# A two-layer gated attention kernel: the order of its first steps, and of the first tile of its second phase

## The edit

Six moves; no operation is added or taken away.

- The sync engine issues the store of the first half of the queries between the stores of the keys and the gathers of the keys (`keys_in`), in every step.
- In step -1, `turn_maxima` stands ahead of a beat's maxima on TensorE instead of at the end of the beat.
- Three operations of `setup_magnitudes` that read loaded weights (two maxima, one absolute value, 128 x 1024 each) go from step 0, beat 8, to step -2, beat 9.
- `batch_scales(1)` goes from step 0, beat 15, to step 1, beat 9; the layers' parts W1, W1_LOWER and W2 from step 0, beat 15, and step 1, beats 2 and 5, to step 1, beats 0, 4 and 6.
- The first product of layer 1 waits for the parts W1 and W1_LOWER only, no longer for W2.
- At the start of the second phase, `high_x(0)` and `low_x(0)` stand ahead of `exp_c(0)` and `max_c(0)`.

```diff
@@ sync: keys(b) split
                 sp.dma_start(rows(k_dram[1]), KHL[:, 1]).then_inc(k_out, 16)
+
+            def keys_in(b):
+                if not here(b):
+                    return
                 sp.wait_ge(k_out, 32 * (b + 1))
...
                 queries_out(s + 2, 0)
+                keys_in(s + 2)
                 messages_out(s, 2)
@@ tensor
                     if b == 0 and u == 0:
-                        pe.wait_ge(w_set, PARTS_SET)
+                        pe.wait_ge(w_set, UNITS_SET + 8)
...
                 scores(s, k)
+                if s == -1 and k in TURNS:
+                    turn_maxima(s + 1, k - TURNS[0])
                 maxima(*maxima_at(s, k))
...
-                if k in TURNS:
+                if s >= 0 and k in TURNS:
                     turn_maxima(s + 1, k - TURNS[0])
@@ vector
-            def setup_magnitudes():
-                dve.wait_ge(setup_mm, MERGED)
+            def weight_magnitudes():
+                dve.wait_ge(w_loaded, 16 * len(WEIGHTS_IN))
                 nc.vector.tensor_reduce(TOPS[:, W1:W1 + 1], W1A, ...)
                 nc.vector.tensor_reduce(TOPS[:, W2:W2 + 1], W2T..., ...)
                 nc.vector.scalar_tensor_tensor(W1ABS[0], W1A, -1.0, W1A, ALU.mult, ALU.max).then_inc(w_set, 1)
+
+            def setup_magnitudes():
+                dve.wait_ge(setup_mm, MERGED)
                 for g in range(CH):
...
+                    elif s == -2 and k == 9:
+                        weight_magnitudes()
                     beat(s, k)
...
                     elif s == SETUP and k == 15:
                         layer_units()
                         batch_scales(0)
+                    elif s == SETUP + 1 and k == 0:
+                        layer_parts(W1)
+                    elif s == SETUP + 1 and k == 4:
+                        layer_parts(W1_LOWER)
+                    elif s == SETUP + 1 and k == 6:
+                        layer_parts(W2)
+                    elif s == SETUP + 1 and k == 9:
                         batch_scales(1)
-                        layer_parts(W1)
-                    elif s == SETUP + 1 and k == 2:
-                        layer_parts(W1_LOWER)
-                    elif s == SETUP + 1 and k == 5:
-                        layer_parts(W2)
@@ second phase, scalar
+            high_x(0)
             exp_c(0)
-            high_x(0)
@@ second phase, vector
-            max_c(0)
             low_x(0)
+            max_c(0)
```

More of the change, by code:

```diff
@@ L2008, in add_e @@
                 nc.vector.scalar_tensor_tensor(YD[:, c], pw[b][:], SC[:, t % 3, 2:3], SWD[:, c], ALU.mult, ALU.mult).then_inc(pw_read[b], 1)
+            low_x(0)
             max_c(0)
-            low_x(0)
             nc.vector.scalar_tensor_tensor(GID[:], UNIT[:, 0:1], 1.0 / X_SCALE, GATE[:, 2:3], ALU.mult, ALU.mult).then_inc(units, 1)
```

## The computation

```python
x = x + tanh(g_xattn[0]) * L0_xattn(layernorm(x), ctx, ...)  # see below
x = x + tanh(g_ffn[0])   * einsum('bsd,ed->bse', layernorm(x), identity)
x = x + tanh(g_xattn[1]) * linear_attention(layernorm(x), ctx, ctx)
x = x + tanh(g_ffn[1])   * quantized_swiglu_mlp(layernorm(x), ...)

# L0_xattn
q = conv1(x, to_q_w, to_q_b); k = conv1(source, to_k_w, to_k_b)
k = v = einsum('bdm,mk->bdk', k, proj_k)               # 1024 -> 128 landmarks
scores = einsum('bdhn,bdhk->bhnk', qh, kh) / 4         # 16 heads of 16
msg = softmax(scores) @ v
h = concat([x, conv1(msg, merge_w, merge_b)])
h = relu(batchnorm(conv1(h, mlp_w1, mlp_b1)))
return conv1(h, mlp_w2, mlp_b2)
```

## Where the time went without the edit

| what | value |
|---|---|
| time, median of 3 runs | 1255.64 us (1247.32 to 1256.09) |
| profiled execution: its own time / span of its profile | 1247.67 us / 1245.9 us |
| PE (TensorE matmul) busy | 1064.3 us, 85% |
| DVE (VectorE) busy | 895.9 us, 72% |
| ACT (ScalarE) busy | 562.6 us, 45% |
| POOL (GpSimd) busy | 325.5 us, 26% |
| mean granted TensorE clock | 0.928 of full speed |
| mean DMA rate | 122 GB/s |

### One profiled run, no edit

How to read it: one execution, slowest core, us unless ns; L and a number is a source line. 1 busy time by engine, 2 the same in 40 slices (tenths; PEclk the granted TensorE clock), 3 DMA queues, 4 the chain that set the end, 5 groups by cost and what they waited for, 6 DMA issues and landing times. The chain is left out here.

```text
span 1245.9 us, 16428 instructions
## 1 busy us (share of the span) xinstructions
PE 1064.3 (85%) x5888; PEld 548.3 (44%) x5888; DVE 895.9 (72%) x1706; ACT 562.6 (45%) x814; POOL 325.5 (26%) x280
## 2 busy tenths in 40 slices
PE   5448778999999999969694767999999999999955
PEld 3314443444445453423231334555555555555532
DVE  6776688798988886665624526788778888888862
ACT  2015235455555554637451315544444445445541
POOL 3100013333333331232322302222222232333221
PEclk9669688999999998979897978999999999999988
DMA  6553436567585836545434341121211222111000
GB/s 205 165 160 117 123 114 183 167 201 235 183 239 147 256 103 147 159 134 175 148 115 117 120 147 67 58 79 68 68 68 68 70 82 87 69 68 68 35 18 34
DMA packets 77424, 151.56 MB, mean 122 GB/s; under 512 B 28768, under 2 KB 33504, under 8 KB 76320
## 3 DMA queue, kind: packets, MB, share of 16 engines
q1 hardware_dynamic: 63120, 95.73, 24.9%
q10 hardware_dynamic: 8352, 33.56, 8.1%
q0 software_dynamic: 5872, 21.24, 5.6%
HBM read 106.45 MB, written 44.04 MB: 121 GB/s over the span
## 5 line engine op out<-in xcount | busy, mean ns | idle before, releaser
L1095 DVE TENSOR_REDUCE NMAX<-pm 128x4 f32<-128x512 f32 x256 | 164.1, 683 | 85.4 <-PE pm L415 84.8
L743 ACT ACTIVATE PT<-ps,SCALE 128x512 f32<-128x512 f32 x256 | 161.1, 680 | 111.0 <-PE ps L415 108.9
L1557 PE MATMUL t_pa<-IT,t_XT 128*128 128x512 f16 x768 | 173.9, 383 | 6.1 <-DVE t_XT L1903 6.1
L415 PE MATMUL pm<-WU,IT 128*128 128x256 f16 x512 | 89.5, 293 | 49.5 <-DVE NMAX L1095 27.1
L415 PE MATMUL pw<-INV,W1MP 128*128 128x512 f16 x256 | 90.4, 394 | 30.8 <-DVE MSG L1126 30.8
L1557 PEld LDWEIGHTS t_pa<-IT,t_XT 128*128 128x128 f16 x768 | 75.8, 99 | 92.1 <-ACT t_XT L1714 6.5
L1814 POOL TENSOR_TENSOR t_RSTD<-t_VE,t_MHALF 128x1 f32<-128x1 f32 x46 | 32.2, 700 | 321.5 <-DVE t_VE L1858 321.5
L415 PE MATMUL pw<-XW,W1P 128*128 128x512 f16 x384 | 96.8, 389 | 3.2 <-DVE XR L1143 2.3
L1727 ACT ACTIVATE t_XBF<-t_XB,t_NMR,t_RSTD 128x1024 bf16<-128x1024 f32 x16 | 19.9, 1241 | 169.5 <-DVE t_NMR L1862 169.5
L415 PE MATMUL ps<-IT,XA 128*128 128x512 f16 x256 | 80.4, 393 | 16.9 <-DMA XA<-k_parts 7.1
L415 PE MATMUL pw<-HH,W2P 128*128 128x512 f16 x256 | 86.5, 386 | 6.6 <-DVE H L1133 5.0
(11 more groups left out here) (288 smaller groups left out, 2057.5 us busy)
## 6 DMA issues: line engine op xcount, KB each, us to landing
head_messages<-MU SPq DMA_DIRECT2D x64, 256.0 KB, 3.3
WG<-in_ctx_t ACTq DMA_DIRECT2D x8, 1024.0 KB, 5.1
WD<-in_x ACTq DMA_DIRECT2D x8, 1024.0 KB, 6.6
q_parts<-WD SPq DMA_DIRECT2D x32, 256.0 KB, 2.9
IT<-q_parts SPq DMA_DIRECT2D x64, 128.0 KB, 2.9
XR<-in_x ACTq DMA_DIRECT2D x8, 1024.0 KB, 7.3
MSG<-head_messages SPq DMA_DIRECT2D x16, 512.0 KB
x<-XR ACTq DMA_DIRECT2D x16, 512.0 KB, 4.9
```

Of the source, the lines that this page charges most:

```text
L415: return nc.tensor.matmul(dst, l, r, start=first, stop=last, **kw)
L743: nc.scalar.activation(PT[:, g % 2, 2 * j + e, :], ps[e][:], ACT.Exp, scale=SCALE[:, b % 3:b % 3 + 1]).then_inc(ps_read[e], 1)
L1095: nc.vector.tensor_reduce(NMAX[:, t:t + 2, 2 * p:2 * p + 2], pm[i][:].rearrange("p (t e k) -> p t e k", t=2, k=LAND), AX_X, ALU.max, negat ...
L1557: return nc.tensor.matmul(dst, l, r, start=first, stop=last, **kw)
```

## Forecast, written ahead of the run

Bound by a dependence chain through TensorE, VectorE and transfers for the first 200 us, then by TensorE. Terms 4.9 + 3.65 + 2 + 2 = 12.5 us took 1255.64 to 1243; likeliest 1241 us, range 1231 to 1250.

## On the chip

New time over old: 0.9943, so faster.

| what | before | after |
|---|---|---|
| time, median of 20 runs each | 1251.81 us (1247.32 to 1258.20) | 1242.80 us (1238.46 to 1250.25) |
| ratio after / before | | 0.9943, 95% interval 0.9927 to 0.9958 |
| profiled execution: own time / span | 1247.67 / 1245.9 us | 1242.87 / 1241.1 us |
| mean granted TensorE clock | 0.928 | 0.929 |

The change makes the kernel faster by 0.57%, which is 7.1 us (5.3 to 9.1). The medians lie 9.0 us apart; the ratio is not their quotient, and the interval belongs to the ratio. The median of before had been 1255.64 us over three runs; over twenty it is 1251.81 us.

A forecast was written before the change was run, and what follows sets the result against it.

The forecast's parts named there:

- the first term: Start of the second phase: tile's parts ahead of the late context start the identity product near 725.4, 4.9 us gained.
- the low clock stays: Start of the second phase: the low TensorE clock remains there, so no more than 4.9 us is gained.
- The magnitudes into idle time: Three 1.2 us operations leave a stretch where TensorE waits 5.77 us, landing where VectorE idles 4.02 us: 3.65 us gained.
- The strongest route to a slower kernel: Late weights delay the first step's maxima by over 4.02 us, and key gathers delay messages: 1262 us; slower 0.04.
- The layers' parts and the second batch's scales moved back: They no longer precede maxima that TensorE awaits for 3.40 us; VectorE nearly full, most comes back, 2 us counted.
- The second turning ahead of a pair of maxima: Turning at 84.95 comes before a pair of maxima, on the chain to the first scores: 1.5 us gained.
- half the bytes ahead of the last query store: Stores and gathers: last query store issued no earlier, but only half the bytes are: 0.5 us gained.

## Afterwards

### Why the prediction was right in time, with one of its four terms mis-sized and two wrong

The forecast was 1241 us, with a range of 1231 to 1250, and chances of 0.58 for faster by over 1%, 0.38 for within 1%, 0.04 for slower. The kernel took 1242.80 us, against 1251.81 before: 0.57% faster, or 7.1 us (5.3 to 9.1). The time lies in the range, but the less likely outcome came in. The forecast summed 12.5 us of gains, and set the median before at 1255.64 us from three runs; over twenty it was 1251.81. The base was 3.8 us too high and the gain 5.4 us too large by the ratio (3.5 us by the medians, which lie 9.0 us apart), which covered most of each other. That the time came out within 2 us of the forecast is luck and says nothing about its terms.

**The main cause of the gain is the new order at the start of the second phase.** With that alone, the kernel before took 1240.23 us, ratio 0.9927 (0.9899 to 0.9956). In the four profiles with the old order there (before, and before with the magnitudes alone, the parts alone or the store order alone changed) the second phase takes 523.3 to 523.7 us; in the seven profiles with the new order it takes 516.5 to 516.8 five times and 519.6 to 519.7 twice: 6.9 or 3.9 us won. What decides between the two is at which clock TensorE runs behind two waits, as the first term shows.

The four terms in turn:

1. *The tile's parts ahead of its context: 4.9 us, and no more, since the low clock at that start stays.* The mechanism was right: ScalarE and VectorE used to handle the context, whose transfer is late, before the operations that TensorE waits for. With the new order the identity product starts 3.44 us after the turning instead of 7.92, so 4.5 us are won, near the forecast. The step that failed is "the low clock stays". TensorE idled 6.13 us before that product and idles 1.51 us now, and the 24 matmuls take 6.88 us instead of 8.24; over us 720 to 760 the granted clock is 0.87 instead of 0.79. A later wait of 2.2 us in the same tile was followed by the low clock too in all four profiles with the old order; there the same 16 matmuls take 3.51 us in the kernel before, against 2.58 in the new order, 0.9 us more. The three pieces, 4.5, 1.4 and 0.9 us, are the 6.8 us by which the first tile's last layer norm starts sooner after the turning (31.9 us instead of 38.7). In five of the seven profiles the term was too small by 2.0 us. In the other two it was too large by 1.0, since 2.9 us were given back: behind waits of 2.2 and 2.0 us, 24 matmuls took 7.03 us instead of 5.34, with a granted clock of 0.74 instead of 1.00, which is 1.6 us, and behind a wait of 3.26 us in the second tile 8 matmuls took 1.03 us instead of 0.62 and the next 16 took 6.04 instead of 5.30, the rest. The clock there is one of two, 1.2 and 2.4 GHz. The Trainium skill, page *TensorE: Matmul & The Clock Gate*, section "What's actually happening", says of a kernel's start that the number of matmuls at the lower clock differs from run to run of the same kernel. The traces show such a difference in the middle of this one: two executions of the same code, with the same waits, differ by 2.9 us from there.

2. *The magnitudes into idle time: 3.65 us.* Right in the place where it was counted. TensorE's wait behind their old place fell from 5.77 to 2.38 us, 3.4 us, and the move alone gave a ratio of 0.9970, which is 3.7 us (1.5 to 6.1). The three operations of 1.2 us ran in step -2 without waiting for weights, and VectorE still idled 0.62 us for TensorE before the first maxima. The strongest route to a slower kernel, weights that land late and hold up the maxima, did not occur. How much of it lasts to the end is said below.

3. *The layers' parts and the second batch's scales moved back: 2 us.* Wrong: alone it gave a ratio of 0.9999 (0.9981 to 1.0018). The prediction itself said that VectorE is nearly full there, and then counted 2 us all the same. VectorE is busy 40.79 of 43 us in that stretch, and 41.58 with the parts moved. TensorE's waits for maxima in the stretch fall from 8.4 to 7.7 us, the messages come up to 3 us sooner in between, and then the deferred operations come back between the two scalings of the messages, which TensorE awaits next. The product that needs the messages starts 0.25 us sooner, counted from the first key store, and at the lower clock.

4. *The second turning ahead of a pair of maxima, 1.5 us, and half the bytes ahead of the last query store, 0.5 us.* No gain from it can be seen. From the first key store to the first copy of messages out of TensorE's banks, five profiles with the old turning have 79.3 to 81.5 us, mean 80.7, and six with the new one 78.4 to 83.4, mean 80.8. The turning itself does come sooner, its second half on average 57.5 us after that store instead of 58.7, and the store of the turned maxima lands 3.1 us sooner (60.6 instead of 63.7). But the first scores start at 68.4 us on average instead of 68.8: in all six profiles with the new turning they wait last for a gather of the keys, where in four of the five with the old one it was the gather of the maxima. The step that failed is the path: with the turning sooner, the first scores hang on the keys and no longer on it. The new store order alone gave 0.9988 (0.9963 to 1.0012); on one chip, the full change gave 0.9918, without the new store order 0.9908, and with the old order in step 5 only 0.9923. The turning by itself was not run. On another chip all moves but the store order gave 12.7 us, and the tile's order, the magnitudes and the parts alone 9.1, 3.7 and 0.1, together 12.9; that leaves nothing for the turning, within intervals of 2 to 5 us to each side.

Corrected, the sum is 6.0 (mean of the seven profiles, (5 x 6.9 + 2 x 3.9) / 7) + 3.4 + 0 + 0 = 9.4 us. Part of the 3.4 us is given back later. Counted from the first key store, the seven kernels with the magnitudes moved are ahead of the four without by 3.2 us at the seventh copy of step 1's messages out of TensorE's banks (206.4 against 209.6). From the first to the fifth such copy in step 5 they take 39.9 us on average (38.4 to 41.6) instead of 38.4 (37.8 to 39.2), and at the end of the first phase the lead is 1.1 us, in a spread of 6 us. In step 5 the scaling of the messages waits for a transfer, the broadcast of the inverse sums. Timeline of VectorE before, then in the first profile of after and in the second:

```profile
475.38 1.23 DVE L1120 TENSOR_TENSOR MSG<-MSG,INV 128x1024 f32<-128x1024 f32 x1 [3.04 <-DMA INV<-inverse_sums]
```

```profile
473.64 1.23 DVE L1130 TENSOR_TENSOR MSG<-MSG,INV 128x1024 f32<-128x1024 f32 x1 [4.98 <-DMA INV<-inverse_sums]
```

```profile
471.15 1.23 DVE L1130 TENSOR_TENSOR MSG<-MSG,INV 128x1024 f32<-128x1024 f32 x1 [2.81 <-DMA INV<-inverse_sums]
```

The first profile of after waits 1.9 us longer there, but the other ten, early or late, wait 2.8 to 3.2 us, so this wait does not explain the 1.5 us, whose cause is open. With some 1.5 us back, 7.9 us are left. The measured gains of the full change are 7.1 us (5.3 to 9.1) in one set of runs and 10.2 us (7.4 to 13.1) in another, on both sides of that.

What stays open: the turning alone, which was not tried; why TensorE's clock falls behind the same waits in some executions and not in others; why step 5 takes longer, as the old store order in that step only changed nothing that can be measured; whether the store order costs something beside the other moves (the three kernels without it in the steady steps gave 0.9898, 0.9915 and 0.9908, the three with it 0.9943, 0.9918 and 0.9923, while on one chip the two orders lie 1.2 us apart and alone it costs nothing); and whether the difference between 7.1 and 10.2 us is more than scatter, since the intervals overlap.

### What to carry to other kernels

Moving work pays where the engine that it leaves was awaited and the engine that it joins idles, as with the three magnitudes (3.4 us); inside a stretch in which VectorE is busy 95% of the time the new order here only changed which wait is seen, and its term in the sum should have been zero. At the start of a phase, the operations that TensorE awaits belong ahead of those whose input arrives late, and a wait taken from TensorE can also return the low clock that followed it: here 1.4 us on one product of 24 matmuls, on top of the 4.5 us. A base from three runs that spread by 8.8 us can be off by as much as half the gain, so a forecast should carry the ratio and not only the time.

### What the runs showed of the hardware

- The same waits of TensorE were followed by different clocks. Behind 3.26 us in the second tile 8 matmuls took 1.03 us in two profiles of the seven with the new order and 0.62 in five; behind 2.2 and 2.0 us in the first tile 24 matmuls took 7.03 and 5.34 us, in the same two and five. Together that is 2.9 us of the second phase.
- In one stretch of step 5 several transfers land late, small ones no less than large ones. Issues of us 455 to 480, before (out<-in, queue, operation, count, KB each, median us from issue to landing):

```profile
x<-XR ACTq DMA_DIRECT2D x1, 512.0 KB, 8.7
...
k_parts<-KHL SPq DMA_DIRECT2D x2, 64.0 KB, 10.8
...
weight_maxima<-WMAX POOLq DMA_DIRECT2D x1, 2.0 KB, 11.6
```

In the same stretch of the first profile of after the three took 13.4, 14.0 and 14.5 us; over the whole kernel before, the median of the first is 4.9 and of the second 2.3 us. The store of 2.0 KB writes 128 x 4 float32 values to an array that is laid out 4 x 128, so each value goes to a place of its own. The Trainium skill, page *DMA: Bandwidth & Descriptors*, section "Rules for kernel authors", says that a last dimension which is not contiguous becomes one descriptor for each element. No run here shows what part of the 11.6 us that is, as the layout was not changed.
- The first key store came 27.3 to 29.8 us into the span in eleven kernels whose code is the same up to there, and the second phase began 716.7 to 722.4 us into it. So absolute times in single profiles differ by up to 2.5 us before any changed operation has run. Counting from the first key store does not narrow that: the start of the second phase lies 689.2 to 695.1 us behind it.
